# Self-attention scores: one 128-column stationary operand for two heads in place of two 64-column tiles

## The diff under test

Both heads of a pair are stored side by side for each batch (batch, head, row in place of head, batch, row), so that the 128 columns of one batch are one stationary operand. One matmul then gives the scores of both heads, in the same 128 partitions of the same bank as before.

```diff
-        qT2 = qT_sb[:, :].rearrange("p (e b q) -> p e b q", e=2, b=CB)
+        qT2 = qT_sb[:, :].rearrange("p (b e q) -> p e b q", e=2, b=CB)
...
                     for b in range(CB):
-                        for e in range(2):
-                            last = nc.tensor.matmul(
-                                psum[e * SQ:(e + 1) * SQ, 3, b * SQ:(b + 1) * SQ],
-                                qT2[:, e, b, :], kT[:, i // 2, b * SQ:(b + 1) * SQ], start=True, stop=True,
-                                skip_group_check=True)
+                        last = nc.tensor.matmul(
+                            psum[:, 3, b * SQ:(b + 1) * SQ], qT_sb[:, b * P:(b + 1) * P],
+                            kT[:, i // 2, b * SQ:(b + 1) * SQ], start=True, stop=True)
                     last.then_inc(p2_s, 1)
```

## What the kernel has to compute

```python
q = (x @ Wq).reshape(b, n, H, HD).transpose(0, 2, 1, 3)     # b = 32, n = 64, H = 16, HD = 128
k = (x @ Wk).reshape(b, m, HKV, HD).transpose(0, 2, 1, 3)   # HKV = 4, m = n
v = (x @ Wv).reshape(b, m, HKV, HD).transpose(0, 2, 1, 3)
q = q * cq + rotate_half(q) * cq
k = k * ck + rotate_half(k) * ck
k = jnp.repeat(k, G, axis=1)                                # G = 4: four query heads share a key head
v = jnp.repeat(v, G, axis=1)
scores = jnp.einsum('bhnd,bhmd->bhnm', q, k) * scale
attn = jax.nn.softmax(scores, axis=-1)
out = jnp.einsum('bhnm,bhmd->bhnd', attn, v)
out = out.transpose(0, 2, 1, 3).reshape(b, n, H * HD)
return out @ Wo
```

## Where the time went without the edit

| | |
|---|---|
| device time, median of 3 runs | 547.91 us |
| the profiled execution's own time | 547.47 us |
| its span in the trace | 545.7 us |
| granted TensorE clock, mean | 0.984 |
| PE busy | 493.3 us (90%) |
| PEld busy | 369.8 us (68%) |
| DVE busy | 370.9 us (68%) |
| ACT busy | 227.2 us (42%) |
| POOL busy | 180.4 us (33%) |
| chain that ended last | PE 64%, DVE 22%, ACT 5%, issue 4%, DMA 3% |

### Profiler output for the unedited kernel

The page is one execution under the profiler, slowest core; times in us unless marked ns, Lnnn a source line. Parts: engine busy times, 40 slices in busy tenths (PEclk is TensorE's granted clock), DMA queues, the critical chain, the costliest instruction groups (busy, mean ns, idle before and its releaser), DMA issues.

```text
span 545.7 us, 10045 instructions
## 1 busy us (share of the span) xinstructions
PE 493.3 (90%) x4120; PEld 369.8 (68%) x4128; DVE 370.9 (68%) x787; ACT 227.2 (42%) x334; POOL 180.4 (33%) x142
## 2 busy tenths in 40 slices
PE   2598988889988999999999999999999999798895
PEld 1456765667765777777777778787778776455553
DVE  6475767676656675556765557765548783899994
ACT  1344645555122231323231323231233225599995
POOL 5064465453000999980100000000001221365620
PEclk9888989999998999999999999999999999999999
DMA  8543425241000111110000000000000000000001
GB/s 246 113 120 95 114 55 153 50 123 54 1 2 0 40 40 59 40 29 2 1 1 1 1 0 2 1 1 1 0 1 1 2 1 0 1 29 31 30 29 40
DMA packets 23630, 20.61 MB, mean 38 GB/s; under 512 B 11424, under 2 KB 19488, under 8 KB 23584
## 3 DMA queue, kind: packets, MB, share of 16 engines
q1 hardware_dynamic: 20192, 15.08, 10.4%
q10 hardware_dynamic: 3392, 4.88, 3.1%
HBM read 15.76 MB, written 2.10 MB: 33 GB/s over the span
## 4 chain that ended last, share of the span: by engine, by line
PE 64%; DVE 22%; ACT 5%; issue 4%; DMA 3%; ACTq 1%
PE psum L1041 14%; PE psum L1043 13%; PE psum L1042 13%; PE psum L349 7%; PE psum L1256 6%; PE psum L1353 6%; DVE hid L902 3%; DVE sc_sb L797 2%; PE psum L1107 2%; PE psum L1127 2%; DVE small L795 2%; DVE rowf L909 2%; DMA ctx_c<-ctxT 1%; ACT sc_sb L549 1%; DVE hn L736 1%
## 5 line engine op out<-in xcount | busy, mean ns | idle before, releaser
L417 POOL TENSOR_TENSOR rstd<-veps,power 128x4 f32<-128x4 f32 (+1 forms) x12 | 14.9, 1246 | 242.0 <-DVE mv L731 242.0
L966 DVE TENSOR_REDUCE small<-psum 128x8 f32<-128x512 f32 x32 | 22.1, 690 | 74.3 <-PE psum L1353 74.3
L597 ACT CAST oT_hi<-psum 128x512 fp32r<-128x512 f32 x64 | 34.4, 589 | 69.7 <-PE psum L1256 69.5
L1041 PE MATMUL psum<-oT_hi,wo_hi 128*128 128x512 f32 x128 | 55.2, 431 | 0.0
L675 ACT COPY pT_sb<-psum 128x512 f32<-128x512 f32 x32 | 18.8, 588 | 85.6 <-PE psum L349 85.6
L783 DVE TENSOR_TENSOR qT_sb<-psum,cosq 128x512 f32<-128x512 f32 x64 | 43.8, 685 | 13.3 <-PE psum L1043 13.0
L1041 PE MATMUL psum<-hT_hi,wq_hi 128*128 128x512 f32 x128 | 50.9, 398 | 1.2 <-DVE kT L777 1.1
L1043 PE MATMUL psum<-oT_lo,wo_hi 128*128 128x512 f32 x128 | 50.8, 397 | 0.0
L1042 PE MATMUL psum<-oT_hi,wo_lo 128*128 128x512 f32 x128 | 50.6, 396 | 0.0
L1043 PE MATMUL psum<-hT_lo,wq_hi 128*128 128x512 f32 x128 | 50.3, 393 | 0.0
L1042 PE MATMUL psum<-hT_hi,wq_lo 128*128 128x512 f32 x128 | 50.3, 393 | 0.0
(11 more groups left out here) (130 smaller groups left out, 1100.0 us busy)
## 6 DMA issues: line engine op xcount, KB each, us to landing
xres<-x SPq DMA_DIRECT2D x4, 512.0 KB, 9.9
stage<-a_wq SPq DMA_DIRECT2D x8, 256.0 KB, 3.2
kbd<-kraw SPq DMA_DIRECT2D x64, 32.0 KB, 2.2
wgv<-f_wgvT ACTq DMA_DIRECT2D x4, 512.0 KB, 4.3
stage<-a_wo SPq DMA_DIRECT2D x8, 256.0 KB, 4.4
stage<-f_wgvT SPq DMA_DIRECT2D x8, 256.0 KB, 2.5
out<-xres SPq DMA_DIRECT2D x16, 128.0 KB, 1.7
ctx_c<-ctxT ACTq DMA_DIRECT2D x8, 128.0 KB, 3.6
```

Source lines behind the costliest of these rows:

```text
L597: nc.scalar.copy(o_rows(oT_hi, g, s, e), bank(4 + e).rearrange("p (t h q) -> p t h q", t=2, h=GH)).then_inc(p2_oh, 1)
L966: nc.vector.tensor_reduce(small[:, 4, 0:CB], ps, AX.X, ALU.max).then_inc(p2_mx, 1)
L1041: nc.tensor.matmul(dst, w_hi, m_hi, start=k == 0, stop=False)
```

## On the chip

The edit cost 3.9% of the run time.

The kernel became slower: 569.37 us (median of 4 runs, 567.98 to 569.86) against 548.53 us of the kernel before (4 runs), a ratio of 1.0386 with a 95% interval of 1.0344 to 1.0428, or 20.8 us more.

The account below looks back on a forecast made before the run. The prediction took TensorE to bound self-attention, with score loads costing the same 0.90 us; about 2 us saved behind the scores and perhaps 1 us from a shorter group gave 3 us off 547.9: 545.0 us, between 540.5 and 556.

Parts of the forecast that it names:

- TensorE sets the pace in self-attention: Self-attention: TensorE streams almost without a gap; scores hold it 1.09 us a pair, 35 us over 32 pairs.
- the loads and not the stream of moving columns set the pace of the half-width group: Score matmuls before the change: 32 half-width loads, one every 0.028 us, set the pace; 34 moving columns keep it too.
- a full-width load goes at the same rate: Changed score matmuls: twice the columns at the same rate, so 16 loads x 0.056 = 0.90 us, as long as today.
- the joint behind the group: From last score matmul's start (310.01 us) to the next full-width one (310.17): about 0.06 without tiling change, 0.10 us less a pair.
- waits for the softmax, at 12 places: Before the transposes TensorE waits for VectorE's softmax; gains there turn into waiting, leaving about 20 pairs x 0.10 = 2 us.
- the new layout of q costs VectorE nothing: VectorE's write of q: no visible cost, as it still writes runs of 64 elements.
- The rival that it named: Full-width scores: 0.109 us floor per instruction, group 1.74 us, 0.65 us more a pair, near 569 us; slower by over 1% 0.2.
- The likeliest case: Whole kernel: 545.0 us, 3 us off 547.9; within 1% given 0.6.

## Afterwards

### Why the prediction was wrong

The prediction put the kernel at 545.0 us, within 1% of before; it took 569.37. The main cause of the 20.8 us lost against before: the score matmuls are bound by the load of their stationary operand, and two column tiles (the matmuls into the upper and those into the lower 64 partitions of PSUM) load theirs side by side. At half width a load took about 0.052 us, the loads of the two tiles overlapped, and so one started every 0.028 us; at full width a load takes 0.111 us and runs alone. Each pair loads 2 x 8 x 128 float32 columns either way (each matmul is two instructions), so its loads went from 32 x 0.028 = 0.9 us to 16 x 0.111 = 1.8 us.

Point by point:

- **That TensorE sets the pace in self-attention, so that what its scores cost reaches the end: right.** The scores of a pair held TensorE for 1.81 us instead of 1.09; 32 x 0.72 = 23 us, and the kernel lost 20.8. With 96 instead of 128 stationary columns the hold was 1.38 us and the kernel took 555.99 us: 32 x 0.43 = 13.8 us less hold, about 13.4 us less time than 569.37.
- **That the loads and not the stream of moving columns set the pace of the half-width group: right about the stream.** With one tile after the other, 32 moving columns instead of 64 left the pace at 0.051 us (0.052), and at full width 32, 64 and 128 moving columns took 569.66, 569.37 and 570.08 us. For two tiles in turn two loads side by side would give 0.052 / 2 = 0.026 us; whether something else adds to make it 0.028 was not tried.
- **That a full-width load goes at the same rate, two half-width ones' time, so that 16 of them take 0.90 us: wrong, and this step carried the forecast.** The prediction took 0.028 us as the time of one 64-column load. It was the distance between two loads that overlapped (32 loads started within 1.01 us). Put in order so that neighbours share a tile, the very same 16 half-width matmuls started a load every 0.052 us (0.051 with half the stream) and the kernel took 569.95 us. The prediction noted that the two tiles stream side by side, and did not ask the same of their loads. By columns the loads are alike: 0.052 us for 64, 0.084 for 96, 0.111 for 128, or 0.81 to 0.88 ns a column.
- **That the joint behind the group, from its last matmul's start to the next matmul's, shrinks by 0.10 us: right in kind, 0.03 us too high.** The last score matmul now starts at 320.03 + 2.00 - 0.278 = 321.75 us and the next full-width one at 321.84, a distance of 0.09 us, against 0.16 before. In column tiles taken one after the other it was still 0.15 us (309.84 + 1.90 - 0.222 = 311.52 to 311.67). These 0.07 us a pair are in the 1.81 us already.
- **That waits for the softmax, at 12 places, take part of any gain: not put to the test, as there was none, and 12 is misread.** It counts the idle time before loads and before matmuls apart; the transposes' matmuls waited at 5 places, 4.7 us in all. The reverse of the step showed: at three of the 5, where VectorE had other work when the scores ended, the longer group cut the wait from 0.91 to 0.20 us. All 5 came to 2.6 us, and these 2.1 us are the size of the gap between 23 and 20.8 us.
- **That the new layout of q costs VectorE nothing: right, as far as the write goes.** The write took 684 ns against 685. With the layout alone the kernel took 548.33 us, 1.003 times the kernel before (1.0004 to 1.0055), so by the interval the layout is worth at most 0.6 of the 3.9%.
- **The rival that it named, no full-width instruction faster than one in 0.109 us and so 569 us, came about.** The number came from the transposes: eight started every 0.109 us. It gave "slower by over 1%" 0.2, because it held that the transposes' own stream could be what set that pace. A 128-column load, 0.111 us, accounts for it alone, and no row showed a load of 128 rows by 128 columns at a faster pace. As a floor the rival was wrong: with 96 columns the pace was 0.084 us. That its time fits to 1 us is in part luck: it had 0.65 us more a pair where 0.72 was measured, and left out the 2.1 us that came back from waiting. The likeliest case should have been built on the pace of the nearest full-width rows, not on a half-width pace doubled.

Two places of the Trainium skill bear on this. "TensorE: Matmul & The Clock Gate", section "LDWEIGHTS (loading the stationary operand)", gives a load's time in nanoseconds as its columns divided by 1.2, whatever the number of rows. The runs agree: for 128, 96 and 64 columns that gives estimates of 107, 80 and 53 ns, and 111, 84 and 52 were measured. "TensorEngine Tiling (Array Packing)", section "Key Properties", says that different tiles can execute loads and matmuls in parallel, and that a change of tiling mode drains TensorE. The order of the tiles agrees with the first (a load every 0.028 us in turn, every 0.052 us one tile after the other). The joint of 0.16 us against 0.09 behind the group fits the second; no run here shows the drain itself.

### What to carry to other kernels

A float32 matmul with few moving columns and a stationary operand of its own was paid by its load here, about 0.87 ns a column; count columns loaded and ask how many loads run at a time, rather than counting instructions. Two half-width column tiles taken in turn loaded at twice the rate of one full-width operand, so joining them halved the instructions and doubled the time of the loads (0.9 to 1.8 us a pair); and the turn matters, since the same matmuls sorted by tile lost all of it. A pace read from a trace (time over count) is not the time of one where tiles overlap: before doubling it, look for a row of the new shape.

### What the runs showed of the hardware beyond that

The order of independent half-width matmuls alone moved the kernel from 548.33 to 569.95 us. Behind a full-width load of 0.111 us, up to 128 float32 moving columns were free: with 32, 64 and 128 the loads of a group took the same 1.86 us. The pace of 0.028 us is not the fastest at which TensorE starts loads: in cross-attention of the kernel before, where 64-column loads go to four tiles in turn, one started every (0.86 - 0.133) / 31 = 0.023 us.

```profile
81.32 0.86 PEld L1071 LDWEIGHTS psum<-xwv,ctx_c 64*64 64x64 f32 x32 [0.17 <-issue]
```

What share the 0.33 us of "issue" ahead of each score group has in the change of tiling was not tried: it stayed 0.33 us whether column tiles or full width followed the row tiles.
